# An audio tower with routed experts: maxima by DMA, bias split on GpSimd, second norm on ScalarE, parts of 7 and 9 groups

### Which function is being tuned?

```python
h = einsum("bnk,ok->bno", spliced, weight) + bias                  # 3 contexts of 128
n = layernorm(h)
q, k, v = rotate(n @ Wq + bq), rotate(n @ Wk + bk), n @ Wv + bv
wei = softplus(where(tril, (k @ q.T) * C ** -0.5, -inf))
h = h + (wei @ v) @ Wp + bp
t = layernorm(h).reshape(-1, 128)
shared = sum over 2 experts of gelu(t @ sw1.T + sb1) @ sw2.T + sb2
top_v, top_i = top_k(softmax(t @ gate_w.T + gate_b), 2)
routed = sum over the 2 chosen of top_v * (gelu(t @ rw1.T + rb1) @ rw2.T + rb2)
out = h + shared + routed
```

### What does the change do?

The maxima over partitions were taken by two custom reductions of GpSimd; now GpSimd stores one column for each in DRAM, loads it back spread over all partitions, and VectorE reduces it. The maxima of the weights are taken in steps -1 and 0. The split of the biases into bf16 parts moves from VectorE to GpSimd; the first products take the unsplit bias row. The second norm is applied by ScalarE with a scale and a shift, as the first one was; VectorE makes the shift and still splits the result. The weights are split in 6 pieces from step 2 on. The parts have 7 and 9 groups; part 0 is routed in five pieces in steps 9 to 13, and its scatters start at step 12 in place of step 11. On TensorE the first norm's transposes stand ahead of the scores, and one sequence instead of two of the next token layer stands there too. The inputs alternate between two buffers in every step.

```diff
-PART_GROUPS = (8, 8)
+PART_GROUPS = (7, 9)
-WGROUPS = 5
-WFIRST = 4
+WGROUPS = 6
+WFIRST = 2
...
-            def join_maxima(i):
-                eng.wait_ge(s_mx, 2)
-                nc.gpsimd.partition_all_reduce(mxall[:, 0:3], mx[:, 0:3], P, ABSMAX).then_inc(s_mxall, 1)
+            def split_biases(i):
+                rest, part, kept = (biasw[:, 4 * n:4 * n + 4, :] for n in range(3))
+                part16 = bias[:]
+                eng.wait_ge(s_folded, 1)
...
+            def spread(n, c):
+                nc.gpsimd.dma_start(maxima[n], mx[:, c]).then_inc(s_mxout[n], 16)
+                eng.wait_ge(s_mxout[n], 16)
+                nc.gpsimd.dma_start(mxrows[n], maxima[n].rearrange("(o p) n -> o p n", o=1).to_broadcast([P, P, c.stop - c.start])
+                                    ).then_inc(s_mxall[n], 16)
...
-            first_step = PART_GROUPS[0] + 3
+            first_step = PART_GROUPS[0] + 5
             per_step = 5
...
-            pipeline([(rstd2, -1), (scatter_four, 0, at(first_step, NG)), (join_gate, 0, at(0)), (join_maxima, 0, at(3)), (rstd1, 2),
-                      (scatter_one, 0, at(first_step, NG))])
-            for n in range((NG + 1 - first_step) * per_step, PART_B[0] * TOP):
+            pipeline([(rstd2, -1), (split_biases, 0, at(-1)), (spread_gate, 0, at(-1)), (spread_maxima, 0, at(0)), (scatter_some, 0, at(first_step, NG - 1)), (rstd1, 2)])
+            for n in range((NG - first_step) * per_step, PART_B[0] * TOP):
                 scatter(n)
...
-            pipeline([(qk, 0), (ranks_early, 0, at(RANK_STEP)), (v_mm, 0), (h_first, 2), (s_mm, 0), (h_rest, 2), (fold_once, 0, at(-2)), (t2, -1), (lg, -2), (t1, 1), (pv, 0)],
+            pipeline([(qk, 0), (ranks_early, 0, at(RANK_STEP)), (v_mm, 0), (h_first, 2, at(0, 1)), (h_rest, 2, at(0, 1)), (t1, 1), (h_first, 2, at(2, NG - 1)), (s_mm, 0), (h_rest, 2, at(2, NG - 1)), (fold_once, 0, at(-2)), (t2, -1), (lg, -2), (pv, 0)],
...
+            def x_norm(g):
+                done(eng, s_xlo, g)
+                done(eng, s_sh2, g + 1)
+                for b in range(GROUP):
+                    last = nc.scalar.activation(xn[0:T, b, :], h_all[0:T, g * GROUP + b, :], ACT.Identity,
+                                                bias=sh2[0:T, b:b + 1], scale=rs2[0:T, b:b + 1])
+                last.then_inc(s_xn, 1)
...
-            pipeline([(v_out, 0), (ln_out, 1), (softplus_abs, 0), (softplus_log, 0),
-                      (h_out, 2), (ln_t_out, 1), (x_t_out, -1), (logits_out, -2), (w_high, 0, at(WFIRST, WFIRST + WGROUPS - 1))], last=NG - 1)
+            pipeline([(ln_out, 1), (w_high, 0, at(WFIRST, WFIRST + WGROUPS - 1)), (x_norm, -1), (v_out, 0), (ln_t_out, 1), (softplus_abs, 0), (softplus_log, 0),
+                      (h_out, 2), (x_t_out, -1), (logits_out, -2)], last=NG - 1)
+            x_norm(NG - 1)
...
-            pipeline([(max_gate, 0, at(-1)), (fold_out, 0, at(-1)), (h2_out, -1), (stats2, -1), (rope_q, 0), (moments2, -1), (shift1, 1), (split_biases, 0, at(-1)), (rope_qs, 0), (rope_k, 0),
-                      (gate_scale, 0, at(1)), (scales, 0, at(4)),
-                      (routing_early, 0, at(first, first + 2)), (x_out, -1),
-                      (max_w1, 0, at(0, 1)), (w_low, 0, at(WFIRST + 1, WFIRST + WGROUPS)), (weights, 0), (stats1, 2), (moments1, 2),
-                      (max_w2, 0, at(1, 2)), (routing_late, 0, at(first, first + 2))])
+            pipeline([(max_gate, 0, at(-1)), (fold_out, 0, at(-1)), (shift1, 1), (max_w1, 0, at(-1)), (h2_out, -1), (stats2, -1), (rope_q, 0), (moments2, -1), (rope_qs, 0), (shift2, -1), (max_w2, 0, at(0)), (rope_k, 0),
+                      (gate_scale, 0, at(1)), (max_rest, 0, at(0)), (scales, 0, at(2)),
+                      (x_split, -1), (w_low, 0, at(WFIRST + 1, WFIRST + WGROUPS)), (routing, 0, at(first, first + 4)), (weights, 0), (stats1, 2), (moments1, 2)])
```

More of the change, by code:

```diff
@@ L60, in build @@
     x_tok = nc.dram_tensor("x_tok", [B * T, 2 * D], F16).ap()
+    maxima = [nc.dram_tensor(f"maxima{n}", [P, w], F32).ap() for n, w in enumerate((1, 3))]
     x_slots = [nc.dram_tensor(f"x_slots{h}", [PART_TILES[h] * TILE, 2 * D], F16).ap() for h in range(2)]
@@ L95, in rank_banks @@
             n = PART_B[h] * E
-            bank = t2_ps if h == 0 else t1_ps
-            return bank[0:T, 0:n], bank[0:T, n:2 * n]
+            if h == 0:
+                return t2_ps[0:T, 0:n], t2_ps[0:T, n:2 * n]
+            return s_ps[0:T, 0:n], t1_ps[0:T, 0:n]
         wt = sb("wt", [P, CTX, D], F32)
@@ L121, in build @@
         onesf = sb("onesf", [1, T], F32)
-        keep = sb("keep", [P, E, MAXB], F32)
+        keep = [sb(f"keep{h}", [P, E, n], BF16) for h, n in enumerate(PART_B)]
         zeros = sb("zeros", [P, ZROWS * 2 * D], F16)
@@ L145, in build @@
         h_all = sb("h_all", [P, B, D], F32)
-        x_alt = h_all[:, B - 3 * GROUP:, :].rearrange("p b n -> p (b n)")[:, 0:CTX * GT].rearrange("p (c n) -> p c n", c=CTX)
+        biasw = h_all[0:BPARTS, B - 4 * GROUP:B - GROUP, :]
+        mxflat = h_all[:, B - GROUP:, :].rearrange("p b n -> p (b n)")
+        mxrows = [mxflat[:, 0:P].rearrange("p (q n) -> p q n", n=1), mxflat[:, P:4 * P].rearrange("p (q n) -> p q n", n=3)]
         st1 = sb("st1", [P, GROUP, 6], F32)
@@ L153, in build @@
         ln_t = carve(GT)
-        scratch = flow[:, taken[0]:taken[0] + 16 * D]
         rparts = carve(4 * GT).rearrange("p (a n) -> p a n", a=4)
@@ L166, in build @@
         ve2 = sb("ve2", [P, GROUP], F32)
+        sh2 = sb("sh2", [P, GROUP], F32)
         xn = carve(GROUP * D).rearrange("p (b n) -> p b n", b=GROUP)
@@ L169, in build @@
         xt_all = sb("xt_all", [P, 2, B * T], F16)
+        x_alt = [xt_all[:, h, B * T - CTX * GT:].bitcast(F32).rearrange("p (c n) -> p c n", c=CTX) for h in range(2)]
         logits_and_second = sb("logits_and_second", [P, B * (E + 1)], F32)
@@ L188, in build @@
         o = max(B * D, GBUF * GROUP * TOP * D)
-        cmp = w32f[:, o:o + 512]
-        o += 512
+        cmp = w32f[:, o:o + TOP * MAXB * E]
+        o += TOP * MAXB * E
         ra_all, rc_all, run_all = (w32f[:, o + n * MAXB * E:o + (n + 1) * MAXB * E] for n in range(3))
@@ L212, in build @@
         s_zero = [sem(f"part{h}_zeroed") for h in range(2)]
-        s_mx = sem("maxima_taken")
-        s_mxall = sem("maxima_joined")
+        s_mxg, s_mx = sem("gate_maxima_taken"), sem("maxima_taken")
+        s_folded = sem("bias_rows_known")
+        s_sh2 = sem("ln2_shift")
+        s_mxout, s_mxall = [sem(f"maxima{n}_stored") for n in range(2)], [sem(f"maxima{n}_spread") for n in range(2)]
         s_scale = sem("scales_chain")
@@ L275, in build, with x_columns @@
         N_FIRST, N_SETUP, N_ATT, N_ATT2 = 2, 6, 3, 4
[L276 to L280, removed]
+        RANK_STEP = PART_GROUPS[0] + 5
+        def x_columns(g, c, b):
+            if g % 2 == 0:
+                return x_in[:, c, b * T:(b + 1) * T]
+            return x_alt[b // 2][:, c, b % 2 * T:(b % 2 + 1) * T]
         segments = [("shared", SJA, 0), ("routed", NTILES // 2, 0), ("shared", SJ - SJA, SJA)]
@@ L317, in _ @@
             assert sum(clears) * CLEAR == SLOTS and CLEAR % (P * ZROWS) == 0
-            assert len(first_loads) == N_FIRST and len(loads) == N_SETUP
+            assert len(loads) == N_SETUP
             x_d = d["x"]
             def load_x(g):
-                done(eng, s_h_mm, g - 1 if g in ALT else g)
-                eng.dma_start(x_buffer(g), x_d[:, :, bass.ds(g * GT, GT)]).then_inc(s_xa if g in ALT else s_x, 16)
+                done(eng, s_h_mm, g - 1)
+                if g % 2:
+                    for h in range(2):
+                        eng.dma_start(x_alt[h], x_d[:, :, bass.ds(g * GT + h * GT // 2, GT // 2)]).then_inc(s_xa, 16)
+                else:
+                    eng.dma_start(x_in, x_d[:, :, bass.ds(g * GT, GT)]).then_inc(s_x, 16)
             def store_x_tok(g):
@@ L328, in store_x_tok @@
                               xsplit[0:T].rearrange("p b h n -> p b (h n)")).then_inc(s_xtok, 16)
-            for dst, src in first_loads:
-                eng.dma_start(dst, src).then_inc(s_first, 16)
             load_x(0)
@@ L369, in _ @@
                 clear_some(5)
-                if g - 4 == WFIRST + WGROUPS - 1:
+                if g - 4 == max(WFIRST + WGROUPS - 1, PART_GROUPS[0]):
                     eng.wait_ge(s_wlo, WGROUPS)
@@ L419, in _ @@
             nc.gpsimd.memset(onesf[:], 1.0)
-            nc.gpsimd.memset(keep[:], 1.0).then_inc(s_const, 1)
+            nc.gpsimd.memset(keep[0][:], 1.0)
+            nc.gpsimd.memset(keep[1][:], 1.0).then_inc(s_const, 1)
             eng.wait_ge(s_const, 1)
-            nc.gpsimd.memset(keep[:, :, 0:1], 0.0)
+            nc.gpsimd.memset(keep[0][:, :, 0:1], 0.0)
+            nc.gpsimd.memset(keep[1][:, :, 0:1], 0.0)
             nc.gpsimd.memset(zeros[:], 0.0).then_inc(s_const, 2)
             eng.wait_ge(s_const, 3)
-            def join_gate(i):
+            n_b = [0]
@@ new lines, in link_b @@
```

(139 more changed lines are left out.)

5 lines of the change are left out of this document (removed).

### Where does the old version spend its time?

One profiled execution on the slowest core, in us unless ns is written; L12 is line 12 of the kernel. 1 busy time (PEld: TensorE's weight loads), 2 busy tenths in 40 slices (PEclk: granted clock), 3 DMA queues, 4 the chain that ended last, 5 costly groups with the idle time before them and its releaser, 6 DMA issues.

```text
span 730.4 us, 19168 instructions
## 1 busy us (share of the span) xinstructions
PE 637.5 (87%) x6890; PEld 549.0 (75%) x6890; DVE 579.2 (79%) x1133; ACT 470.2 (64%) x927; POOL 430.6 (59%) x333
## 2 busy tenths in 40 slices
PE   4777969989799779873999999799999999999982
PEld 3455656766576468762999999698999999999982
DVE  0869859989887868980788888588999989999973
ACT  1234435664335367772888888587888888888870
POOL 0111112111166766787888688068888888888883
PEclk9899989999899989995999999899999999999996
DMA  7704626463423124112444444244444433222121
GB/s 284 264 0 137 199 85 221 138 219 122 136 78 100 39 60 129 50 38 66 108 129 126 122 130 114 77 119 120 131 127 127 106 103 81 52 61 65 49 67 49
DMA packets 108144, 80.87 MB, mean 111 GB/s; under 512 B 20178, under 2 KB 103442, under 8 KB 107797
## 3 DMA queue, kind: packets, MB, share of 16 engines
q1 hardware_dynamic: 86565, 62.14, 27.7%
q0 software_dynamic: 20480, 16.68, 9.4%
q10 hardware_dynamic: 1008, 0.82, 0.4%
HBM read 41.98 MB, written 37.36 MB: 109 GB/s over the span
## 4 chain that ended last, share of the span: by engine, by line
POOL 40%; PE 25%; issue 15%; DVE 13%; DMA 3%; ACT 3%; POOLq 0%; DVEq 0%; SPq 0%; ACTq 0%
POOL x_slots L450 21%; POOL w L459 17%; DVE flow L1005 2%; PE y_ps L518 2%; PE pre_ps L587 2%; PE y_ps L664 2%; PE y_ps L665 2%; PE y_ps L666 2%; PE pre_ps L650 2%; PE pre_ps L651 2%; PE pre_ps L652 2%; DVE st L973 1%; PE xp_ps L578 1%; DMA w<-y_slots,pos 1%; DVE mx L944 1%
## 5 line engine op out<-in xcount | busy, mean ns | idle before, releaser
L838 ACT ACTIVATE flow<-pre_ps,b,down 128x256 f32<-128x256 f32 (+1 forms) x576 | 277.2, 561 | 36.0 <-DVE flow L1195 12.5
L459 POOL DMA_INDIRECT w<-y_slots,pos x128 | 203.7, 1592 | 59.7 <-issue 38.4
L664 PE MATMUL y_ps<-whi,flow 128*128 (+1 forms) x1152 | 208.5, 224 | 9.5 <-DVE flow L1195 9.4
L450 POOL DMA_INDIRECT x_slots<-w,pos x128 | 185.0, 1445 | 53.6 <-issue 46.7
L665 PE MATMUL y_ps<-wlo,flow 128*128 (+1 forms) x1152 | 206.8, 222 | 0.0
L666 PE MATMUL y_ps<-whi,flow 128*128 (+1 forms) x1152 | 206.6, 222 | 0.0
L1195 DVE SCALAR_TENSOR_TENSOR flow<-flow,up 128x1024 f16<-128x1024 f32 (+1 forms) x144 | 182.3, 1266 | 0.4
L1188 DVE TENSOR_SCALAR flow<-flow,up 128x1024 f16<-128x1024 f32 (+1 forms) x144 | 115.5, 802 | 64.5 <-PE y_ps L666 34.9
L664 PEld LDWEIGHTS y_ps<-whi,flow 128*128 128x128 f16 (+1 forms) x1152 | 135.2, 117 | 16.3 <-DVE flow L1195 10.1
L665 PEld LDWEIGHTS y_ps<-wlo,flow 128*128 128x128 f16 (+1 forms) x1152 | 135.3, 117 | 0.9
L666 PEld LDWEIGHTS y_ps<-whi,flow 128*128 128x128 f16 (+1 forms) x1152 | 135.4, 118 | 0.0
(11 more groups left out here) (160 smaller groups left out, 1108.3 us busy)
## 6 DMA issues: line engine op xcount, KB each, us to landing
x_slots<-zeros SPq DMA_DIRECT2D x40, 256.0 KB, 5.5
xr_in<-x_slots SPq DMA_DIRECT2D x80, 128.0 KB
y_slots<-flow SPq DMA_DIRECT2D x80, 128.0 KB
flow<-in_x SPq DMA_DIRECT2D x12, 750.0 KB, 6.9
w<-in_rw SPq DMA_DIRECT2D x2, 2048.0 KB, 10.9
x_tok<-xsplit SPq DMA_DIRECT2D x16, 250.0 KB
out<-h_all SPq DMA_DIRECT2D x16, 250.0 KB
h_all<-in_x SPq DMA_DIRECT2D x4, 750.0 KB, 8.0
```

The costliest lines, as they stand in the source:

```text
L450: nc.gpsimd.indirect_dma_start(x_slots[h], bass.IndirectOffsetOnAxis(ap=pos[0:T, b, k:k + 1], axis=0), rows_all[0:T, b, :], None).then_inc ...
L459: nc.gpsimd.indirect_dma_start(gat[0:T, g % GBUF, b, k, :], None, y_slots[h], bass.IndirectOffsetOnAxis(ap=pos[0:T, g * GROUP + b, k:k + 1 ...
L664: nc.tensor.matmul(dsts[t], h, hi, start=first and f == 0, stop=False)
L838: last = nc.scalar.activation(gel[:, par, f * TILE:f * TILE + n], pre_ps[:, par, f // 2, (f % 2) * TILE:(f % 2) * TILE + n], ACT.Gelu, bia ...
```

### How long did it take before?

| | |
|---|---|
| time, median of 3 runs | 733.56 us (733.37 to 738.4) |
| the profiled execution's own time | 732.28 us |
| its span | 730.4 us |
| TensorE busy | 637.5 us, 87% |
| VectorE busy | 579.2 us, 79% |
| ScalarE busy | 470.2 us, 64% |
| GpSimd busy | 430.6 us, 59% |
| mean granted TensorE clock | 0.949 |
| shares of the chain that ended last | GpSimd 40%, TensorE 25%, issue 15%, VectorE 13%, ScalarE 3% |

### What did the forecast say?

The prediction took GpSimd's row scatters and gathers to bound the end; 733.6 us plus 36 for the longer tail minus 26 for the shorter attention stage gave 743.6 us, range 730 to 757.

### Did it help?

Run time went up by 5.5%.

The changed kernel took 775.2 us (median of 4 runs, 773.4 to 776.9) against 734.0 us before (then also 4 runs): a ratio of 1.055, interval 1.050 to 1.060. It is slower by 41 us, four times the loss that was forecast. The profiled execution's span is 773.9 us against 730.4, 43.5 us more.

The account below looks back on a forecast made before the run.

Parts of the forecast that it names:

- a tail longer by 36 us: Behind the last second-norm step: five more scatters +9, two more tile pairs +12, eight more gathers +15, together +36 us.
- the shorter attention stage: Attention stage: maxima -12, bias split -3, the twelve-odd steps -7, routing -4, together -26 us.
- Parts of 7 and 9 lengthen the tail: GpSimd's end behind the last second norm: more scatters, tile pairs and gathers remain, together +36 us.
- Eight more gathers behind the last tile: GpSimd's end: 72 gathers remain behind part 1's tile pairs instead of 64, +15 us.
- Five more scatters: GpSimd behind the last second norm: scattering starts at step 12, leaving 108 scatters instead of 103, +9 us.
- The two more tile pairs behind part 1's scatters: TensorE in the tail: part 1 has 22 tile pairs after its scatters, 2 more at about 5.9 us, +12 us.
- The partition maxima's idle stretches go, about -12: Attention stage's chain: idle stretches of 5.28 and 8.18 us go for two short transfers each, about -12 us.
- the bias split leaves VectorE, about -3: VectorE's start in the attention stage: the bias split no longer stands there, about -3 us.
- Routing in five pieces, about -4: Attention stage: routing part 0 in five pieces shortens it by about 4 us.
- The norm's move to ScalarE gains little, about -7: Twelve-odd attention steps: each loses about 1 us of VectorE work but gains little, about -7 us.
- a loop of 13.1 us through several engines: Attention steps: TensorE's products, then softplus, then the weights already make a 13.1 us loop, so less VectorE work gains little.

### Why the forecast had the direction and not the size

The main cause of the 41 us is the routing of part 0 in five pieces, with the later start of the scatters that hangs on it, together with the parts of 7 and 9 groups: with all this put back the kernel took 744.3 us instead of 775.2. Of these 31 us the parts are worth about 10 (put back alone: 764.8 us) and the routing, with parts of 8 and 8, about 20; the old routing with parts of 7 and 9 was not run. The rest of the loss is the bias split on GpSimd: with that back on VectorE too, the kernel took 731.5 us, against 733.0 before (ratio 0.997, interval 0.994 to 1.000). What then remains of the change (maxima by DMA, second norm on ScalarE, weight parts from step 2, the new order on TensorE) makes, taken together, no difference beyond that; whether single ones cancel was not tried.

The forecast was 743.6 us (730 to 757): a tail longer by 36 us and an attention stage shorter by 26. The step that failed is the shorter attention stage: the stage grew by 25 us. Maxima and bias split were put at a gain of 15 us and cost 11.3; the routing was put at a gain of 4, and the four steps around it took 13.4 us more; the norm's move was put at a gain of 7 and gave none. The direction came out right although only the tail was forecast to lose, and that at twice its size, so it is luck in part. Point by point:

- **"Parts of 7 and 9 lengthen the tail": right, and oversized.** The tail grew by 18.4 us. Eight more gathers behind the last tile were sized 15 us and cost 12.1 (119.3 to 131.4). Five more scatters were sized 9 us and cost 3.9: the 108 left took 1.81 us each, stops included, where the 103 before had taken 1.86. Why is open. The two more tile pairs behind part 1's scatters, sized 12 us, showed as 3.8. From the last scatter to the issue of the last tile's store it took 8.1 us more (135.9 before, 144.0 after, by the rows below). Before, part 1's first gather (599.9 us) came only behind part 0's last (598.3), and 8.6 us behind that store's issue. After, part 0's last gather was issued at 611.2 us, GpSimd waited for tiles until 632.6, and that is 4.3 us behind the store's issue. So some 4.3 of the 8.1 us fell into slack that the tiles had before; the sum should have taken the later of the two chains. SyncE's queue, the last stores of tiles before and then after:

```profile
585.74 5.48 SPq L392 DMA_DIRECT2D y_slots<-flow  x3
```

```profile
620.16 8.13 SPq L398 DMA_DIRECT2D y_slots<-flow  x4
```

- **"The partition maxima's idle stretches go, about -12; the bias split leaves VectorE, about -3": the largest miss.** The forecast took the bias split off VectorE and charged GpSimd nothing for it. GpSimd needed 16 us for it, in front of a store that it waited 7.25 us for, in front of the first norm's root. TensorE stood still for 18.7 us, and the first attention output came 19 us later. The gain was real but later: at the fifth addition, behind the places of both old reductions, 11 us of loss were left. With parts and routing put back, moving the split back to VectorE brought the first addition from 60.2 to 50.7 us and the kernel from 744.3 to 731.5 us.
- **"Routing in five pieces, about -4": wrong in sign.** The slots came in step 12, one step later than before, although part 0 was a group smaller, and the scatters came with them. With parts of 8 and 8 they come two steps later: the new routing left 113 instead of 103 scatters behind the last norm, and the tail was 13.8 us longer (477.5 against 463.7). In step 12 itself five scatters stood between the slots and the next first norm's root, and VectorE waited 7.5 us. Starting the scatters one step later shortened the four steps from 74.4 to 65.7 us, and the same scatters then lengthened the tail by 6.9, so the time hardly moved (773.1 us). A later start of the scatters was not made good there: part 1's tiles and the gathers follow on them.
- **A wait that was not foreseen.** With 7 groups the row loads of part 0 are issued one input earlier. The loads and the store behind them kept SyncE's queue for 19 us, and TensorE waited 9.5 us for the next tokens. With the loads one round later a wait of 5.75 us was left in the next step, and the stage gained 3.4 us. Before, the next input too was issued 20 us behind the first of these loads, and TensorE waited 1.9 us; what makes the difference is open. How much of the 19 us is the transfers' size and how much their short rows was not tried.
- **"The norm's move to ScalarE gains little, about -7": it gained nothing.** The forecast's own reason, a loop of 13.1 us through several engines, was near the measured step; with it the term would have been nought. VectorE was busy 65.4 instead of 72.4 us of the same 80 us, and a step took 13.3 us in the mean of five, as before. By the chain of waits, what holds the step is a circle through several engines. The two rows are the stretch from 107 to 187 us, before and then after (stretch, length, busy us of TensorE, its weight loads, VectorE, ScalarE and GpSimd with instruction counts, granted clock, DMA share, GB/s):

```profile
107.00:187.00 80.00, 73.21 (x489) 53.63 (x487) 72.44 (x203) 46.98 (x82) 14.51 (x24) 0.98 0.55 173
```

```profile
107.00:187.00 80.00, 73.24 (x505) 53.70 (x504) 65.43 (x182) 53.61 (x104) 14.51 (x24) 1.00 0.54 168
```

The chain of waits after shows the circle of one step, from the statistics of one group's first norm to those of the next: GpSimd's root, the addition, the rotary products, the scores on TensorE, the softplus on ScalarE, the weights.

```profile
157.55 0.88 DVE st L1014 x4
...
159.26 1.02 POOL rs L477
...
160.49 0.70 DVE h_all L1081
...
164.72 1.30 DVE flow L1051 x2
...
167.27 0.89 PE xp_ps L619 x8
...
170.85 0.89 DVE st L1014 x4
```

With the first norm's shift at the head of VectorE's list, GpSimd's root is part of every step: VectorE waits about 1.5 us for it each time. Before, the shift stood behind the addition, the second norm's statistics and moments and a rotary product, and by VectorE's timeline it waited for the root only three times in all. That this order costs what the norm's move saved is argued from the chain; no run put the shift back alone.

### What carries over to other kernels?

An engine with much idle time is not free where its list is in order: ask what stands behind the moved work in that list, and when it is needed. Where one engine issues all late transfers, as GpSimd does here, ask when they start and how many are left at the end: here a stage made 6.6 us shorter by starting them one step later was paid back with 6.9 us at the end. When two chains meet before a wait, a change of one counts only past the other's end.

### What did the runs show of the hardware?

Element-wise work on 3 partitions of 512 elements took on GpSimd, in the kernel after, 0.60 us for a copy, 1.26 for a subtraction and 1.56 for a product with a per-partition scalar; VectorE, with the split put back there, needed 0.41, 0.68 and 0.47 us for the same. The Trainium skill, "GPSIMD Engine Reference", section 4.1, puts operations of two inputs at about twice VectorE's time, and the subtraction agrees with 1.85; those of one input it calls roughly line-rate, without a ratio; here the copy took 1.5 times and the product 3.3 times as long as on VectorE.

The first store of maxima, 0.5 KB and the first DMA that GpSimd issues, took 7.8 us to land, the second, 1.5 KB, 2.4 us. The issues of the kernel after (names, queue, count, KB, us to landing):

```profile
maxima<-mx POOLq DMA_DIRECT2D x1, 0.5 KB, 7.8
maxima<-mx POOLq DMA_DIRECT2D x1, 1.5 KB, 2.4
```

The Trainium skill, "DMA: Bandwidth & Descriptors", section "Anatomy of one DMA — SWDGE (gpsimd) path", gives such a transfer a fixed cost of about 2.0 us; the second comes near it, the first does not. Loads in flight do not explain the first: from 30 to 42 us the DMA engines were busy for less than 1% of the time. In the run with the first norm's root put ahead of the split, the same store, issued 10 us later, again took 7.9 us on idle DMA engines; in the run with parts, routing and bias split put back it was issued at 18.1 us, with the weights being loaded, and took 11.1. What the first one waits for was not tried.

A wait also cost by the clock: TensorE's granted clock was 1.00 of full speed (2.4 GHz, the higher of its two levels) from 25 to 29 us; after 18.7 us of standing still it was 0.50 (1.2 GHz) from 44 to 54 us, and 1.00 again from 58 to 62. The eight products of the value path took 2.07 us from 46.2 us on and 1.14 us from 97.4.
